# One chain for the norm ahead of the first scan, with half of its rows moved to ScalarE

## The diff under test

Norm 4 (half 0, ahead of the first scan) becomes "whole": the statistics of all 16 tiles come first, then one chain of Newton steps over 16 columns makes `rstd` and `shift`, where before each eight tiles had their own chain, the first one taking turns with the second half's statistics, and the second one with the rows of tiles 0 to 7. Tiles 0 to 7 are now normalised by ScalarE, in its `columns` (`normalise`), with scale and bias; tiles 8 to 15 by VectorE as before. Both start when the one chain has ended. Norm 5 keeps its form.

```diff
-DVE_ROWS = {(0, 1), (1, 0), (1, 1), (PASSES, 0), (PASSES, 1)}
+DVE_ROWS = {(0, 1), (1, 0), (1, 1), (PASSES, 1)}
-WHOLE = {0, PASSES - 1}
+WHOLE = {0, PASSES - 1, PASSES}
...
-            def layernorm(h, k, rows, by_turns, first_rows=()):
+            def layernorm(h, k, rows, by_turns):
...
                 if k in WHOLE:
-                    if k >= H:
+                    if k == PASSES - 1:
                         for g in range(G4):
                             yield from rows(g)
                     for j in range(2):
-                        yield from moments(j, k < H)
+                        yield from moments(j, k != PASSES - 1)
                     yield from deviation(slice(0, NB))
                     return
...
-                yield from both(deviation(eight(1)), iter(first_rows))
+                yield from deviation(eight(1))
...
-                first_rows = () if h else normalised(h, PASSES, 0)
-                return layernorm(h, PASSES + h, rows, by_turns=(h == 0), first_rows=first_rows)
+                return layernorm(h, PASSES + h, rows, by_turns=False)
```

## What the kernel has to compute

```python
x = x + 0.5 * ffn(layernorm(x))      # 8 experts, 128 -> 512 -> 128, gelu, the best expert alone, times its gate
x = x + attn(layernorm(x))
x = x + 0.5 * ffn(layernorm(x))

def attn(u):
    omega = clip(softplus(u @ W_omega.T + b_omega), 1e-4, 100)
    zeta = sigmoid(u @ W_zeta.T + b_zeta)
    A = omega * omega
    S = 1 / (1 + DT * DT * A)
    d = 1 - zeta
    F = u @ W_B.T + b_B
    # one step after the other, over 256 steps
    z, y = d*(S*z - DT*A*S*y) + F_z,  d*(DT*S*z + S*y) + F_y
    return xs @ C.T + u @ D_mat.T

def layernorm(x):
    return (x - mean(x)) / sqrt(var(x) + 1e-5)
```

## The kernel as it stood

| | |
|---|---|
| median of 3 runs | 411.29 us (409.98 to 411.3) |
| profiled execution | 410.37 us, span 407.6 us |
| PE busy | 317.3 us (78%) |
| VectorE (DVE) busy | 278.0 us (68%) |
| ScalarE (ACT) busy | 212.2 us (52%) |
| chain that ended last, by engine | PE 50%, DVE 26%, issue 6%, DMA 5%, ACT 4% |

### Profiler output for the unedited kernel

How to read it: one execution, slowest core, us unless ns; L and a number is a source line. 1 busy time by engine, 2 the same in 40 slices (tenths; PEclk the granted TensorE clock), 3 DMA queues, 4 the chain that set the end, 5 groups by cost and what they waited for, 6 DMA issues and landing times.

```text
span 407.6 us, 9576 instructions
## 1 busy us (share of the span) xinstructions
PE 317.3 (78%) x2638; PEld 252.1 (62%) x2638; DVE 278.0 (68%) x1355; ACT 212.2 (52%) x583; POOL 135.5 (33%) x159
## 2 busy tenths in 40 slices
PE   5503999988858799993496478289998978999990
PEld 4502999976743388961234272177876868899880
DVE  4996685364494999789889979987866986211110
ACT  2731677246537866521761068145742286677550
POOL 2005726127750014440000000275030053777641
PEclk9999999798875999997579557779999859999996
DMA  6996314002630001113000301233000313321110
GB/s 207 314 343 170 111 49 130 22 21 72 183 91 0 1 8 37 34 33 103 1 2 0 92 13 40 78 104 92 3 27 14 104 53 93 105 85 54 47 40 13
DMA packets 29312, 30.47 MB, mean 75 GB/s; under 512 B 4048, under 2 KB 24784, under 8 KB 29008
## 3 DMA queue, kind: packets, MB, share of 16 engines
q1 hardware_dynamic: 24144, 17.28, 13.8%
q0 software_dynamic: 5120, 12.59, 10.3%
HBM read 17.27 MB, written 12.58 MB: 73 GB/s over the span
## 4 chain that ended last, share of the span: by engine, by line
PE 50%; DVE 26%; issue 6%; DMA 5%; SPq 5%; ACT 4%; DVEq 1%; POOL 0%; POOLq 0%; ACTq 0%
PE y_ps L632 20%; PE h_ps L617 5%; DVE state L1260 5%; PE h_ps L619 5%; PE h_ps L618 4%; DVE step_pf L1256 4%; PE shared L670 3%; PE y_ps L628 3%; DVE stats L920 3%; PE shared L683 3%; DMA x_rows<-xhl 2%; PE shared L522 2%; SPq L360 2%; DVE fetched L1162 2%; PE h_ps L548 2%
## 5 line engine op out<-in xcount | busy, mean ns | idle before, releaser
L798 ACT ACTIVATE hT<-h_ps,b 128x128 f32<-128x128 f32 x368 | 105.0, 368 | 64.2 <-PE h_ps L619 63.9
L632 PE MATMUL y_ps<-w,hT 128*128 (+1 forms) x736 | 111.8, 297 | 0.8 <-ACT hT L798 0.8
L632 PEld LDWEIGHTS y_ps<-w,hT 128*128 128x128 f32 x736 | 93.9, 200 | 7.5 <-issue 0.8
L617 PE MATMUL h_ps<-xT,w 128*128 (+1 forms) x368 | 73.7, 230 | 5.4 <-ACT xT L788 3.3
L619 PE MATMUL h_ps<-xT,w 128*128 (+1 forms) x368 | 74.2, 231 | 0.0
L618 PE MATMUL h_ps<-xT,w 128*128 (+1 forms) x368 | 73.8, 230 | 0.0
L455 POOL DMA_INDIRECT fetched<-x_rows,from_row x32 | 30.6, 955 | 90.8 <-DMA x_rows<-xhl 80.8
L1260 DVE TENSOR_REDUCE state<-step_pf 128x16 f32<-128x48 f32 x256 | 51.3, 200 | 4.0
L1256 DVE TENSOR_TENSOR step_pf<-step_m,state 128x32 f32<-128x32 f32 x256 | 47.8, 187 | 4.7
L617 PEld LDWEIGHTS h_ps<-xT,w 128*128 (+1 forms) x368 | 38.3, 104 | 9.4 <-issue 5.4
L788 ACT ACTIVATE xT<-xT_ps 128x256 f16<-128x256 f16 x64 | 24.3, 384 | 28.9 <-PE xT_ps L601 15.6
(11 more groups left out here) (139 smaller groups left out, 525.8 us busy)
## 6 DMA issues: line engine op xcount, KB each, us to landing
x_rows<-x SPq DMA_DIRECT2D x16, 256.0 KB, 2.8
x_rows<-xhl SPq DMA_DIRECT2D x16, 256.0 KB, 2.4
x<-x_in SPq DMA_DIRECT2D x8, 256.0 KB, 4.9
step_pf<-w_in SPq DMA_DIRECT2D x1, 2048.0 KB, 11.7
w<-w_in SPq DMA_DIRECT2D x1, 2048.0 KB, 10.3
x<-new_rows SPq DMA_DIRECT2D x8, 256.0 KB, 4.1
fetched<-x_rows,from_row POOLq DMA_INDIRECT x32, 2.8
out_w<-out_w_in SPq DMA_DIRECT2D x1, 256.0 KB, 8.7
```

The costliest lines, as they stand in the source:

```text
L617: pe.matmul(o, high, x_high, start=True, stop=False)
L632: ins = pe.matmul(y_ps[i % 2][:, 0:D], hT[i % 2][:, c * P:(c + 1) * P], flat[:, bass.ds(e * F + c * D, D)], start=False, stop=(c == FC - 1))
L798: act.activation(hT[i % 2][:, c * P:(c + 1) * P], h_ps[i % 2][:, c * P:(c + 1) * P], ACT.Gelu, bias=b1[:, bass.ds(e * FC + c, 1)], scale=1 ...
```

## Expected

The prediction took the norm feeding the first scan as the bound, with everything behind waiting for it. The last uT copy moves from 124.3 to about 125.5 us, so 411.3 + 1.2 = 412.5 us, range 410.6 to 414.4.

## Timing with the edit

Run time stayed within half a per cent, up by 0.38%.

| | before | after |
|---|---|---|
| median | 410.37 us (408.01 to 411.3, 14 runs) | 412.09 us (410.06 to 413.21, 14 runs) |
| ratio, 95% interval | | 1.0038 [1.0024, 1.0052] |
| profiled execution, its span | 410.37 us, 407.6 us | 413.21 us, 410.4 us |
| VectorE busy, instructions | 278.0 us, 1355 | 275.1 us, 1335 |
| ScalarE busy, instructions | 212.2 us, 583 | 215.4 us, 591 |

A forecast was written before the change was run, and what follows sets the result against it.

The forecast's parts named there:

- no difference beyond 0.5%: Whole kernel: time stays within 0.5% of before, chance 0.70; faster by over 0.5% had 0.06, slower 0.24.
- The mechanism: Norm before the first scan: TensorE gets group 1 only at 122.2 us, with three groups left instead of two from 122.14.
- its growth of 1.2 us: Last uT copy moves from 124.3 to about 125.5 us; projections, coefficients and scan shift with it.
- ScalarE's eight rows: Norm before the first scan: ScalarE's rows take 3.19 us, as at 198.6, so until 122.2 us.
- The common scale: Merged chain on VectorE: statistics, aggregation, var, twelve links and copies from 112.6 us make the scale ready at 118.9 us.
- The last three groups of transposes and their copies: TensorE after ScalarE's rows, from 122.2 us: three groups remain, 3 x 1.1 us.
- VectorE's saved time: VectorE after the norm: it waits for ScalarE anyway, 4.97 us before, so the saving buys nothing.
- The loss was to reach the end nearly whole: Behind the norm: the rest of the chain is dependent, so nearly all of the 1.2 us reaches the end.
- The way to 414.5 us: Projections: PE idle grows from 3 to almost 5 us, clock recovers later, 2 us more; slower by over 0.5%, chance 0.24.

## Looking back

### Why the prediction held, and which of its sizes did not

The forecast was 412.5 us, 1.2 us over the 411.3 us known then, and no difference beyond 0.5% as the likeliest outcome. Measured were 412.09 us against 410.37, ratio 1.0038 with an interval of 1.0024 to 1.0052, or 1.0 to 2.1 us more. A second set of runs gave 1.0042. The mechanism held, but not every size. That the forecast time itself lies only 0.4 us off is in part luck: its base, the median of three executions, was 0.9 us above the later median of 14, and its growth of 1.2 us was 0.4 us or so under the measured one.

**The main cause.** ScalarE's eight row operations, 3.19 us, stand behind the one scale of the merged chain, and TensorE cannot transpose its second group of four tiles, nor the third and fourth that stand behind it in its order, until they are done. With the merged chain kept and all sixteen rows given back to VectorE the kernel took 410.86 us against 410.71 (ratio 1.0001, interval 0.9989 to 1.0013): the whole loss is gone. In the trace the last copy of transposed rows into `uT` starts 14.1 us behind the first statistics of this norm there, as before the change (14.2 and 14.1), and 15.0 and 15.1 us in two traces of the change. With ScalarE's eight rows made twice in the changed kernel it starts at 18.1 us and the kernel takes 414.7 us.

**The slower engine costs only in this place.** With two chains kept and only the rows moved to ScalarE, these started 6.7 instead of 8.7 us behind the first statistics, beside VectorE's second chain; the copy started at 13.0 us and the kernel took 410.05 us (ratio 0.9988, interval 0.9972 to 1.0005), so not slower. Neither half of the change makes the kernel slower on its own. Together they lose, since the merge makes the first rows' scale late (their `shift` was written 6.5 us behind the first statistics, now 8.5) and the move puts the slower row, 0.40 us for 0.26, where nothing runs beside it but rows that TensorE takes last. The merge alone gives nothing either: the last scale comes 2.2 us earlier, and VectorE's rows 0 to 7, which stood in the gaps of the second chain, take 2.1 us behind it.

**The sum, step by step.**

- The common scale was expected 8.8 us behind the first statistics, at 118.9 us, by adding the rows of VectorE's timeline. These terms add up to 118.8, and 118.9 + 3.19 for ScalarE's rows is 122.1 and not 122.2; without the two roundings the same sum gives 1.0 us of loss, not 1.2. The scale was ready at 8.7 us in one trace and 8.9 us in the other. This step held.
- ScalarE's eight rows were taken at 3.19 us from the same operation in the second half's norm. They took 3.19 us.
- The last three groups of transposes and their copies were counted at 3 x 1.1 = 3.3 us. From the start of the second group to the last copy it took 3.0 us in both traces (123.75 to 126.77 in one). ScalarE's rows ended 0.2 us earlier than summed in one trace and as summed in the other. So the term of the groups was too large by 0.3 us: the way from the first statistics to the last copy grew by 0.9 us, the mean of two traces of each kernel, not by 1.2.
- VectorE's saved time was to buy nothing. Its wait for ScalarE, ahead of the coefficients, went from 4.97 to 7.88 us. This held.
- The loss was to reach the end nearly whole. This held in the traces: from the first step of the scan to the end of the span it is 274.4 to 274.9 us in seven traces of five kernels, also with 3.2 us added ahead.
- The way to 414.5 us, a granted clock that rises later and slows the projections, did not come. TensorE had no work for 5.3 us in place of 3.3, but the clock stayed high for 5 us of it. It rose 23.8 and 23.9 us behind the first statistics in two traces of the change, and 24.3 and 22.1 us behind them in two of the kernel before. The last 16 projections took 3.57 and 3.54 us with the change, and 4.19 and 3.53 us before. The Trainium skill ("TensorE: Matmul & The Clock Gate", section "Part 1: The HAM clock gate") says that the point at which the clock changes varies from run to run of one kernel. The two traces of the kernel before agree, and differ by 2.2 us in it.

**What stays open.** The way from the first statistics to the scan explains 0.9 us of a measured 1.6 (1.0 to 2.1). The rest lies neither behind the first step of the scan, beyond 0.2 us, nor plainly in the load of x that the norm waits for: that wait was 0.57 and 0.22 us in two traces of the change and nothing in two of the kernel before, but 1.14 us with two chains and ScalarE's rows, which was not slower. The rest does lie within the span, whose mean over the executions on one chip went from 408.55 to 410.02 us. The part ahead of the norm varies by 2.2 us from execution to execution, and seven traces are too few to say whether its mean differs. With ScalarE's rows made twice nothing was left over: the way to the scan was 4.0 us longer than before, and so was the time. That the forecast of 1.2 us lies between 0.9 and 1.6 is partly chance.

One rule of the Trainium skill bears on the rows: "ScalarE: Activation LUTs", section "Rules for kernel authors", gives about 0.3 us per activation and 0.83 ns per element, an estimate of 0.41 us for 128 elements. The trace agrees, with 0.40 us for each of the eight in a row (3.19 / 8).

### What to carry to other kernels

When rows move to a second engine, ask when its input is there and what stands behind its last row. Here the helper's rows shortened the way by 1.2 us where they ran beside a chain that had to run anyway, and lengthened it by 0.9 us where they started behind it and the next engine waited for them. Merging two short chains delays the first half's result, here by 2.0 us; judge a merge and a move together, as two changes that are each harmless can take from each other what made them so. Count places from the last common event, not from the start of the span, when the executions differ by more than the effect.

### What the runs showed that was not expected

- The granted clock outlasted idle time of TensorE by quite different amounts. It fell 1.6 and 2.7 us after TensorE's last work in the two traces of the kernel before, and 5.0 and 4.7 us after in those of the change. With ScalarE's rows made twice, a program that is the same up to there, it fell after 3.0 us, so the change alone does not set this.
- Newton links over 16 columns took what links over 8 took: 0.17 us, one every 0.21 and 0.20 us. With another operation between, a pair of a link and a row took 0.33 us. So the first eight rows were not free before the change: they took 0.13 us each on top of the link's slot, and the change saves that together with one whole chain. Of the 2.2 us by which the last scale comes earlier, 1.2 came with two chains and the rows alone moved to ScalarE (`shift` 9.45 us behind the first statistics in place of 10.69); the other 1.0 us is the merge.
- The way from the first scan step to the end, 274.4 to 274.9 us, repeats within 0.2%, while the 110 us ahead of the norm, which hold the loads of the inputs and the exchanges over DRAM, vary by 2%.
